# The start of an attention layer: input fetched first, weight and head splits shared out anew

### What does this kernel compute?

```python
def _ada_norm(x, cond, g, b, w, bw):
    shift, scale = jnp.split(cond @ w + bw, 2, axis=-1)
    return _layer_norm(x, g, b) * (1.0 + scale[:, None, :]) + shift[:, None, :]

# x (16, 512, 512), cond (16, 512), 16 heads of 32, FF = 2048, all float32
residual = x
h = _ada_norm(x, cond, ln1_g, ln1_b, ada1_w, ada1_b)
q = _split_heads(h @ wq + bq)
k = _split_heads(h @ wk + bk)
v = _split_heads(h @ wv + bv)
q = _apply_rotary(q, sin, cos)
k = _apply_rotary(k, sin, cos)
scores = jnp.einsum('bhqd,bhkd->bhqk', q, k) / np.sqrt(HD)
scores = jnp.where(attn_mask[:, None, None, :], scores, -jnp.inf)
attn = jax.nn.softmax(scores, axis=-1)
out = jnp.einsum('bhqk,bhkd->bhqd', attn, v)
x = residual + out.transpose(0, 2, 1, 3).reshape(x.shape) @ wo + bo
residual = x
h = _ada_norm(x, cond, ln2_g, ln2_b, ada2_w, ada2_b)
return residual + jax.nn.gelu(h @ ff_w1 + ff_b1, approximate=False) @ ff_w2 + ff_b2
```

### What does the change do?

- The input `x` lies in another order in DRAM (two tiles of 128 rows side by side for each partition). Its two halves are fetched first and fourth, the first query weights between the two halves of the conditioning weights; several later fetches change place or queue (ScalarE issues the second conditioning's, the last value weights' and some of the stack's).
- ScalarE writes the high part of the normalised input straight from the banks in fp32r (`high_start`) for three chunks of four, and the high part of the first unit's queries and keys (`hi_qk`); VectorE wrote these before.
- VectorE subtracts for the low parts of the second halves of the three weights; GpSimd did before.
- The first four projections use four banks (0, 1, 7, 6) and are cut into `project_high` and `project_low`, some of which stand ahead of and right behind the second half of the conditioning product. Filler matmuls (`warm`) read a tile set by `memset`.
- The lists of steps of all engines are in a new order up to the feed-forward part, above all in the first two units.

```diff
--- before.py
+++ after.py
...
+        warm_set = sem("warm_set")
...
-        QK_BANK = ((0, 1, 0, 1), (0, 1, 0, 0), (0, 0, 1, 0), (1, 1, 0, 1))
+        QK_BANK = ((0, 1, 7, 6), (0, 1, 0, 0), (0, 0, 1, 0), (1, 1, 0, 1))
...
         def qk_bank(n, j):
-            return dense[QK_BANK[n][j]]
+            return banks[:, QK_BANK[n][j], :]
...
+            def project_high(j, c):
+                name, col = "wq" if j % 2 == 0 else "wk", (j // 2) * P
+                pe.wait_ge(w_hi_done, weight_turn(name, 0))
+                for p, h in enumerate(h_t):
+                    pe.wait_ge((h_hi_done, h_lo_done)[p], c + 1)
+                    nc.tensor.matmul(qk_bank(0, j)[:], W[name][0][:, c, col:col + P], h[:, c, :], start=(c == p == 0), stop=False)
+            def project_low(j, chunks):
+                name, col = "wq" if j % 2 == 0 else "wk", (j // 2) * P
+                pe.wait_ge(w_lo_done, weight_turn(name, 0))
+                for c in chunks:
+                    last = nc.tensor.matmul(qk_bank(0, j)[:], W[name][1][:, c, col:col + P], h_t[0][:, c, :], start=False, stop=(c == KC - 1))
+                if KC - 1 in chunks:
+                    last.then_inc(qk_done, 1)
...
             def warm(count):
-                pe.wait_ge(ident_in, 16)
-                pe.wait_ge(ada_in[0][0], 16)
+                pe.wait_ge(warm_set, 1)
                 for _ in range(count):
-                    nc.tensor.matmul(dense[0], ident[:], ada[0][:, 0, 0, :], start=True, stop=True)
+                    nc.tensor.matmul(dense[0][:, 0:HALF], h32_start[:, 0, 0:P], h32_start[:, 0, 0:HALF], start=True, stop=True)
...
+            def warm_ident(count):
+                pe.wait_ge(ident_in, 16)
+                for _ in range(count):
+                    nc.tensor.matmul(dense[0][:, 0:P], ident[:], ident[:], start=True, stop=True)
             def start():
                 transpose_start(0)
+                conditioned(0, 0)
                 transpose_start(1)
-                conditioned(0, 0)
-                warm(1)
+                transpose_start(2)
                 transpose_conditioned(0, 0)
-                transpose_start(2)
-                warm(1)
+                warm(6)
                 transpose_start(3)
-                warm(1)
-                warm(1)
+                warm_ident(4)
+                project_high(2, 0)
                 conditioned(0, 1)
+                project_high(2, 1)
                 transpose_conditioned(0, 1)
-                warm(1)
-                warm(1)
-                project(0, 0, 0, 0, range(0, 1))
-                project(0, 0, 1, 0, range(0, 1))
-                project(0, 0, 0, 0, range(1, 2))
-                project(0, 0, 1, 0, range(1, 2))
-                project(0, 0, 0, 0, range(2, 4))
-                project(0, 0, 1, 0, range(2, 4))
-                pe.wait_ge(raw_done, 1)
-                project(0, 0, 2, 0, range(0, 1))
+                project_high(0, 0)
+                project_high(0, 1)
+                project_low(0, range(0, 2))
+                project_high(1, 0)
+                project_low(2, range(0, 1))
+                project_high(1, 1)
+                project_low(2, range(1, 2))
+                pe.wait_ge(ada_sum_done, 2)
+                project_high(3, 0)
+                project_high(0, 2)
+                project_high(0, 3)
+                project_low(0, range(2, 4))
+                project_high(2, 2)
...
+            def high_start(c):
+                act.wait_ge(h_hi_done, c)
+                if c % 2 == 0:
+                    act.wait_ge(norm_ready, c // 2 + 1)
+                nc.scalar.activation(h_t[0][:, c, :].rearrange("p (t n) -> p t n", t=TT),
+                                     banks[:, START_BANK:START_BANK + TT, c * P:(c + 1) * P], ACT.Identity,
+                                     scale=gain[0][:, c, 0:1], bias=shift[0][:, c, 0:1]).then_inc(h_hi_done, 1)
...
+            def hi_qk(j):
+                act.wait_ge(rot_done, j + 1)
+                nc.scalar.activation(part_tile(0, j), raw_tile(0, j), ACT.Copy).then_inc(part_hi_done, 1)
...
+            def load_ada2(i):
+                act.dma_start(ada[1][:, 2 * i:2 * i + 2, :],
+                              dram["ada2_w"].rearrange("(c p) n -> p c n", p=P)[:, 2 * i:2 * i + 2, :]).then_inc(ada_in[1][i], 16)
+            def load_wv():
+                act.dma_start(W32["wv"][:, :, HALF:H], dram["wv"][1]).then_inc(w_in["wv", 1], 16)
+            def stack_hi(j):
+                dst = (q_stack if j % 2 == 0 else k_stack)[0]
+                act.wait_ge(part_hi_done, j + 1)
+                for hh in range(GRP):
+                    act.dma_start(f32(dst[0:HD, GRP + hh, :]), f32(part_tile(0, j)[hh * HD:(hh + 1) * HD, :])).then_inc(hi_stacked[j % 2], 16)
...
                 norm_start(1)
+                high_start(1)
                 copy_conditioned(0, 1)
                 weight_half_hi('wk', 0)
                 norm_start(2)
+                high_start(2)
                 norm_start(3)
+                high_start(3)
                 weight_half_hi('wv', 0)
                 raw_qk(0, 0, 0)
+                load_ada2(0)
                 raw_qk(0, 0, 1)
+                hi_qk(0)
                 weight_half_hi('wq', 1)
+                raw_qk(0, 0, 2)
                 weight_half_hi('wk', 1)
-                raw_qk(0, 0, 2)
+                hi_qk(1)
+                load_ada2(1)
+                put(0, 0)
                 raw_qk(0, 0, 3)
-                put(0, 0)
                 put(1, 0)
                 put(0, 1)
-                sums_of_exps(0, 0, 0, 1)
                 put(1, 1)
...
-            def weight_lo(name):
-                dve.wait_ge(w_hi_done, weight_turn(name, 0))
-                nc.vector.tensor_tensor(W[name][1][:, :, 0:HALF], W32[name][:, :, 0:HALF], f32(W[name][0][:, :, 0:HALF]),
+            def weight_lo(name, half=0):
+                cols = slice(half * HALF, (half + 1) * HALF)
+                dve.wait_ge(w_hi_done, weight_turn(name, half))
+                if half > 0:
+                    dve.wait_ge(w_lo_done, weight_turn(name, half) - 1)
+                nc.vector.tensor_tensor(W[name][1][:, :, cols], W32[name][:, :, cols], f32(W[name][0][:, :, cols]),
                                         ALU.subtract).then_inc(w_lo_done, 1)
...
+            def low_start(c):
+                dve.wait_ge(h32_done, c + 1)
                 dve.wait_ge(h_hi_done, c + 1)
                 nc.vector.tensor_tensor(h_t[1][:, c, :], h32_start[:, c, :], f32(h_t[0][:, c, :]), ALU.subtract).then_inc(h_lo_done, 1)
...
-            def hi_qk(n, j):
-                dve.wait_ge(rot_done, 4 * n + j + 1)
-                if n > 0:
-                    dve.wait_ge(q_stacked if j % 2 == 0 else k_stacked, STACKED * (2 * n + j // 2))
-                nc.vector.tensor_copy(part_tile(n, j), raw_tile(n, j)).then_inc(part_hi_done, 1)
...
+            def low_qk(j):
                 dve.wait_ge(part_hi_done, j + 1)
                 dve.wait_ge(h_lo_done, KC)
-                nc.vector.tensor_tensor(lo_start[:, j, :], tile, f32(part_hi[:, j, :]), ALU.subtract).then_inc(part_lo_done, 1)
+                nc.vector.tensor_tensor(lo_start[:, j, :], raw[:, j % 2, :], f32(part_hi[:, j, :]), ALU.subtract).then_inc(part_lo_done, 1)
...
             def start():
+                nc.vector.memset(h32_start[:, 0, :], 1.0).then_inc(warm_set, 1)
+                norm_stats(0, 0)
+                norm_stats(0, 1)
                 nc.vector.memset(cond[:], 0.0).then_inc(cond_set, 1)
+                normed(0, 0)
+                norm_stats(0, 2)
+                normed(0, 1)
+                normed(0, 2)
+                norm_stats(0, 3)
                 dve.wait_ge(vecs_in, 16)
                 dve.wait_ge(cond_set, 1)
                 nc.vector.tensor_copy(cond[:, :, 0:B], vecs[:, VECS['cond']].rearrange('p (c b) -> p c b', b=B)).then_inc(cond_set, 1)
+                normed(0, 3)
+                norm_params(0, 0)
+                split_start(0)
+                weight_lo('wq')
+                low_start(1)
+                norm_params(0, 1)
+                weight_lo('wk')
+                low_start(2)
                 nc.vector.tensor_scalar(vecs[:, VECS['bq']], vecs[:, VECS['bq']], SCALE, None, ALU.mult).then_inc(bq_scaled, 1)
-                norm_stats(0, 0)
-                norm_stats(0, 1)
-                normed(0, 0)
+                low_start(3)
+                norm_stats(1, 0)
                 dve.wait_ge(mask_in, 16)
                 nc.vector.tensor_scalar(mask[:], mask8[:], 1.0, -MASKED, ALU.subtract, ALU.mult).then_inc(mask_set, 1)
-                normed(0, 1)
-                norm_stats(0, 2)
-                norm_stats(0, 3)
-                normed(0, 2)
-                normed(0, 3)
-                norm_params(0, 0)
-                weight_lo('wq')
-                split_start(0)
-                split_start(1)
-                norm_params(0, 1)
-                weight_lo('wk')
```

(160 more changed lines are left out.)

883 lines of the change are left out of this document (455 added, 428 removed).

### What does the profiler show before the change?

How to read it: one execution, slowest core, us unless ns; L and a number is a source line. 1 busy time by engine, 2 the same in 40 slices (tenths; PEclk the granted TensorE clock), 3 DMA queues, 4 the chain that set the end, 5 groups by cost and what they waited for, 6 DMA issues and landing times.

```text
span 410.2 us, 5836 instructions; the slowest of 8 cores (405.6 to 410.2 us)
## 1 busy us (share of the span) xinstructions
PE 390.2 (95%) x1960; PEld 291.2 (71%) x1960; DVE 243.3 (59%) x461; ACT 241.4 (59%) x527; POOL 141.8 (35%) x144
## 2 busy tenths in 40 slices
PE   1989979989999999999999999999999999999996
PEld 1568568645687657676554888888888888888885
DVE  3698978997988888878889574662301311111013
ACT  1355868898999999899976384574442122222220
POOL 3133975563779185830654400030314000000000
PEclk9999989998999999999999999999999999999999
DMA  7997555343251525264634580000000110000002
GB/s 204 304 298 241 146 138 118 82 112 83 62 123 41 141 66 119 50 136 130 185 127 141 194 245 12 0 0 2 1 2 0 42 62 0 0 2 0 0 2 103
DMA packets 21290, 38.08 MB, mean 93 GB/s; under 512 B 3960, under 2 KB 7546, under 8 KB 20428
## 3 DMA queue, kind: packets, MB, share of 16 engines
q1 hardware_dynamic: 18060, 31.41, 28.8%
q10 hardware_dynamic: 3200, 6.29, 4.7%
HBM read 23.50 MB, written 2.17 MB: 63 GB/s over the span
## 4 chain that ended last, share of the span: by engine, by line
PE 84%; DVE 6%; DMA 3%; issue 2%; POOL 1%; SPq 1%; ACT 1%; ACTq 0%; DVEq 0%; POOLq 0%
PE banks L970 21%; PE banks L977 21%; PE banks L380 9%; PE banks L456 7%; PE banks L472 6%; PE banks L487 6%; PE banks L404 5%; PE banks L392 5%; DMA x_res<-in_x 2%; DVE h_b L1586 1%; DVE h_t_lo L1404 1%; DMA q_stack<-q_stack 1%; PE banks L357 1%; PE banks L507 1%; POOL h_t_lo L1932 1%
## 5 line engine op out<-in xcount | busy, mean ns | idle before, releaser
L1474 DVE TENSOR_REDUCE neg_max<-banks 128x1 f32<-128x512 f32 x128 | 83.6, 682 | 17.4 <-PE banks L456 16.5
L1829 DVE TENSOR_TENSOR act_t_lo<-act,act_t_hi 128x512 fp32r<-128x512 f32 x32 | 22.6, 705 | 113.8 <-ACT act_t_hi L1319 113.8
L1065 ACT ACTIVATE banks<-banks,neg_max 128x512 f32<-128x512 f32 x128 | 85.2, 668 | 6.3 <-DVE neg_max L1474 5.8
L1058 ACT ACTIVATE probs<-banks 128x512 f32<-128x512 f32 x128 | 71.1, 601 | 14.4 <-PE banks L472 12.2
L1311 ACT ACTIVATE act<-banks,vecs 128x512 f32<-128x512 f32 x32 | 22.0, 688 | 97.7 <-PE banks L970 93.1
L456 PE MATMUL banks<-k_stack,q_stack 97*128 97x512 f32 x128 | 49.4, 417 | 3.4 <-issue 2.4
L970 PE MATMUL banks<-h_t_hi,w_hi 128*128 128x512 f32 x128 | 50.3, 393 | 0.5 <-POOL h_t_lo L1932 0.5
L970 PE MATMUL banks<-h_t_hi,w_lo 128*128 128x512 f32 x128 | 49.9, 390 | 0.0
L970 PE MATMUL banks<-h_t_lo,w_hi 128*128 128x512 f32 x128 | 49.8, 389 | 0.0
L977 PE MATMUL banks<-w_hi,act_t_lo 128*128 128x512 f32 x128 | 49.8, 389 | 0.0
L977 PE MATMUL banks<-w_hi,act_t_hi 128*128 128x512 f32 x128 | 49.8, 389 | 0.0
(11 more groups left out here) (147 smaller groups left out, 708.5 us busy)
## 6 DMA issues: line engine op xcount, KB each, us to landing
ada<-in_ada_w SPq DMA_DIRECT2D x4, 1024.0 KB, 11.2
w<-in_ff_w ACTq DMA_DIRECT2D x4, 1024.0 KB, 6.8
o<-recip_scratch SPq DMA_DIRECT2D x32, 64.0 KB, 2.1
w<-in_ff_w SPq DMA_DIRECT2D x2, 1024.0 KB, 8.5
out<-x_res SPq DMA_DIRECT2D x8, 256.0 KB, 2.1
q_stack<-part_hi SPq DMA_DIRECT2D x28, 64.0 KB, 2.0
k_stack<-part_hi SPq DMA_DIRECT2D x28, 64.0 KB, 2.0
q_stack<-q_stack SPq DMA_DIRECT2D x7, 256.0 KB, 3.1
```

The lines of the kernel that those rows point to most:

```text
L1058: nc.scalar.activation(probs(u, s)[:, hh, :], second_bank(u, i)[0][:], ACT.Exp).then_inc(exp_done, 1)
L1065: nc.scalar.activation(first[i % 3][:], first[i % 3][:], ACT.Exp, bias=neg_max[:, half, i:i + 1], accum_out=sums[:, half, i:i + 1]).then_i ...
L1474: nc.vector.tensor_reduce(neg_max[:, half, i:i + 1], first[i % 3][:], AX_X, ALU.max, negate=True).then_inc(max_done, 1)
L1829: nc.vector.tensor_tensor(act_t[1][:, j % RING, :], act32[:, j % 2, :], f32(act_t[0][:, j % RING, :]), ALU.subtract).then_inc(act_lo_done, 1)
```

### How fast was the old version?

| | us |
|---|---|
| Time of the kernel before, median of 3 runs | 413.52 (412.05 to 457.78) |
| Span of the profiled execution, slowest core | 410.2 |
| Spans of the eight cores | 405.6 to 410.2 |
| TensorE matmuls busy | 390.2 (95%) |
| VectorE busy | 243.3 (59%) |
| ScalarE busy | 241.4 (59%) |
| GpSimd busy | 141.8 (35%) |

### Did it help?

The kernel now needs 3.0% more time.

| | before | after |
|---|---|---|
| Time, median of 4 runs each, us | 413.12 (412.05 to 457.78) | 425.53 (424.02 to 468.93) |
| Ratio after to before | | 1.0295 (95% interval 1.0255 to 1.0334) |
| Span of the profiled execution, slowest core, us | 410.2 | 424.6 |
| Spans of the eight cores, us | 405.6 to 410.2 | 416.9 to 424.6 |

What follows compares the result with a forecast made beforehand. The prediction took TensorE to set the end, with gains possible only in the first 100 us: 413.5 less 3 us at the start and 3.5 us of later waits and clock gives 407 us, between 402.0 and 412.5.

Steps and rivals of the forecast that it cites:

- 3 us won at the start: Before the first projection (21.86 us): projection and query chunks run where TensorE ran filler, taking 3 us off.
- 3.5 us of TensorE's later waits and clock won back: From 50 to 100 us: 3.5 us of 8.0 us of TensorE idling and lower clock return, as GpSimd loses three splits.
- time won before 100 us reaches the end one for one: TensorE, busy for 20.00 of 20.00 us from 100 to 120 us, sets the end; earlier gains should arrive in full.
- both halves of the conditioning weights stand behind as many bytes as before: At the start: with bytes ahead unchanged, the second conditioning product will not start much earlier than 18.89 us.
- The other side: Until 100 us: added ScalarE and VectorE work delays TensorE, 3 us lost; 413.5 or 416.5 us; slower by over 2%, 0.04.

### Why was the prediction wrong?

The forecast was 407 us, 1.6% faster: 3 us won at the start, 3.5 us of TensorE's later waits and clock won back. The kernel became 3% slower. Both gains failed, and the loss that was named as a risk came on top.

Starts of steps below are medians over the cores where they have one decimal, and rows of the slowest core where they have two; spans are medians over the cores with a granted clock of 0.97 or more, compared on one chip.

Main cause, the largest single loss. The change lets ScalarE issue eight stack transfers in the middle of the first scores. Issuing holds ScalarE's own work for 0.6 to 0.8 us each (3.26 and 2.40 us for four on the slowest core), the exponentials behind them free the banks of TensorE's next scores, and TensorE waits 4.5 to 6.0 us at one matmul (5.3 us on the slowest core), with its clock at the lower level afterwards (0.50 from 57.5 to 62.5 us). With these transfers given back to SyncE that wait fell to 1.1 us or less and the span by 4.2 us (420.0 to 415.8, both kernels without filler); put alone into the kernel before, they cost 3.9 us (410.2 to 414.1), where TensorE waited 1.9 to 2.7 us for a copy by ScalarE behind them. The change as a whole costs 12.0 us by this measure (419.8 against 407.8), 12.4 us by the medians of whole times, so these transfers are about a third of it.

That time won before 100 us reaches the end one for one: this step held, with the sign turned. The second scores began 11.0 us later than before, the feed-forward part 11.3 us later.

That the start gives 3 us: wrong, and no row gave its size. The forecast said that both halves of the conditioning weights stand behind as many bytes as before. That is so for the second; ahead of the first, the queue now also has the input's second half. The first conditioning product started at 12.6 us for 11.7, and the second, which in TensorE's list now stands behind it, the filler and a projection chunk, at 22.4 for 19.4. The input's second half was used 4.8 us sooner, and the first projection matmul ran 1.2 us sooner (21.2 for 22.4), but the first gather of heads came 4.2 us later. On top of this:

- Six calls of filler, 3.73 us of TensorE's time, were put ahead of the last transposes of the input, when the data was already there. I read the filler as filling waits. Without it the first normalised chunk came 2.3 us sooner, but only 1.1 us arrived at the end (416.9 to 415.8). One reason can be read from the clock: with the filler it was 1.00 from 20 to 25 us on all eight cores, and in the five kernels without it 0.50 to 0.75 on two to seven of the eight.
- One operation on the mask, 1 KB of data, was moved behind the second input's statistics. It ran at 30.55 us for 2.23 us in place of 0.41, when VectorE should have rotated the first queries, and SyncE, whose store waits for it, loaded the last key weights only at 33.12 us. With the operation and its load moved to the front, the first scores began over 3 us sooner, and about 2 us arrived: 419.8 to 417.8 in the changed kernel, and 5.6 to 3.7 us over the kernel before once the filler and ScalarE's transfers were undone. Which of the two, VectorE's hold or the late load, did it was not separated. The forecast did not look at the mask at all.

That 3.5 us of the later waits come back, as GpSimd loses three splits: wrong. From 50 to 60 us GpSimd's busy time did fall, from 8.22 to 2.57 us, and TensorE's fell with it, from 7.46 to 4.71. With two of the three splits given back to GpSimd the time did not move (3.8 us over before; 3.7 us with the splits on VectorE). A busy share of 8.22 of 10 us in one stretch was no proof that the engine was what ended the waits.

The other side was named with its mechanism, more ScalarE work and DMA issues making TensorE wait and its clock fall, and priced at 3 us in the middle (4.2 measured for the issues alone, 5 us lost there in all) and at no loss at the start, 416.5 us at most. What failed is the size and the chance: the start lost 6 us instead of keeping or losing a gain of 3, and the case had a chance of 0.04. It also called VectorE and ScalarE over 80% busy up to 100 us; from 50 to 60 us they were at 78% and 72%, and even so ScalarE had no room. Its new work could have been priced from the kernel before: SyncE's issues of the same stack rows take 2.49 and 2.50 us for four there, so eight are 5 us, and ScalarE's list in the first scores had only waits of up to 1.2 us before 56 us to absorb them.

Adding up: transfers 4.2, mask about 2 and filler 1.1 us make 7.3 us; undone all together they gave 8.3 us, so 1.0 us is their interplay or noise. About 3.7 us remain, 0.8 us of it already there at the first gather and 3.0 us at the second scores (65.1 us for 62.1). Two guesses were tried, the place of a split and a cast in the lists, and the engine of two splits; both changed nothing for the better. The cause of this rest stays open. What the traces show there is a lower clock (the 20 to 25 us named above, and 0.50 to 0.70 from 60 to 65 us on all eight cores), and a wait of up to 2.3 us for the last low rows of the first stacks, whose transfers SyncE issues at 56.4 us for 51.5 in the kernel before. The order of the other steps, the remaining work taken over by ScalarE, and the later first conditioning weights weren't separated. Some cores of the changed kernel lose some microseconds more from 200 to 240 us (the slowest one waits 2.56 us at 215.07 us for nothing the profile shows), which was not followed up either.

The Trainium skill, in "Trainium Kernel Development and Optimization", section Key Constraints, says that transfers issued by several engines run on the same 16 DMA engines, and that issuing from several at once saves only the issuing sequencer's time. The rows agree on the issue time: what SyncE saved (4.99 us for eight), ScalarE paid (5.66 us for eight).

### What carries over to other kernels?

A transfer that an engine issues costs a place in that engine's list: price it as work, at its duration in the issuing engine's row, and never put it between two steps that TensorE waits for. In lists written by hand, one small step with a wait (here a mask of 1 KB, and the store behind it) holds all that stands behind it; look for each moved step, not for the moved bytes. Filler for the clock belongs where TensorE would wait anyway, not in front of a step whose data is there; but weigh what it holds before taking it out, as the clock fell without it.

### What did the runs show of the hardware that was not expected?

Some of VectorE's operations stretch beside a GpSimd operation. The mask operation took 2.23 us beside GpSimd's weight split (30.10 to 32.50 us) and 0.41 without; it ended at 32.78 us, 0.28 us after GpSimd's. The kernel before has the same with another operation:

```profile
23.94 2.38 POOL L1949 TENSOR_TENSOR wv_lo<-wv,wv_hi 128x1024 fp32r<-128x1024 f32 x1 [8.38 <-ACT wv_hi L1028]
24.01 2.87 DVE L1404 TENSOR_TENSOR h_t_lo<-h_start,h_t_hi 128x512 fp32r<-128x512 f32 x1
```

Its twin without a neighbour takes 0.69 us. So a split on GpSimd (2.4 us) costs VectorE 1.8 to 2.2 us if one of these operations falls into it. By the Trainium skill, "SBUF — State Buffer", section Who interferes with whom, a VectorE instruction with two inputs in SBUF, or in a mode that uses two ports, contends with GpSimd for one pair of ports; in those modes the one that issues first has the pair for its whole instruction and the other is blocked. The rows agree: in both pairs GpSimd starts first, and VectorE ends 0.28 and 0.56 us after it; whether the mask operation, with its one input, ran in such a mode is not shown.

After the long wait TensorE ran at its lower clock level, 1.2 GHz (0.50 of the full 2.4 GHz), while it was busy again (stretches of the changed kernel):

```profile
55.00:57.50 2.50, 0.00 (x0) 0.00 (x0) 0.00 (x0) 0.31 (x1) 0.00 (x0) 0.77 0.44 104
57.50:60.00 2.50, 1.36 (x6) 1.21 (x6) 0.56 (x1) 2.12 (x6) 0.00 (x0) 0.50 0.91 223
60.00:62.50 2.50, 2.50 (x12) 2.31 (x11) 1.91 (x6) 1.83 (x5) 0.00 (x0) 0.50 0.62 134
62.50:65.00 2.50, 2.50 (x17) 2.32 (x17) 2.47 (x6) 1.68 (x4) 0.96 (x1) 0.87 0.47 105
```

The filler held the clock. These are two kernels on one chip, both with the early mask, which differ before 30 us only in the filler; core 0 of the kernel with filler, then core 5 of the one without:

```profile
10.00:20.00 10.00, 7.66 (x62) 6.89 (x63) 2.53 (x10) 1.57 (x3) 1.37 (x4) 1.00 0.72 226
20.00:30.00 10.00, 8.97 (x66) 6.35 (x65) 7.51 (x16) 7.22 (x11) 1.28 (x1) 1.00 0.91 202
...
10.00:20.00 10.00, 5.49 (x47) 3.97 (x47) 4.64 (x13) 3.34 (x5) 1.56 (x4) 0.96 0.81 251
20.00:30.00 10.00, 9.73 (x64) 7.33 (x64) 6.39 (x16) 5.64 (x8) 2.30 (x1) 0.87 0.94 245
```

TensorE was busy for 5.49 of the 10 us before in place of 7.66, and then had 0.87 of its clock in place of 1.00, which by my estimate (0.13 of 10 us) takes back 1.3 us of the 2.3 us that leaving the filler out had won.
